# Attention scores and maxima on row groups of the array, and one maximum reduction over two banks

## The chip, the cores and the metric

One Trainium2 chip, eight cores, one program on all of them. Each core holds one sequence of 1024 tokens and computes everything that its own 256 output tokens need; the cores exchange nothing. The metric is the device time of the slowest core in microseconds.

## The reference, cut to what matters

Input `x` is (2, 1024, 288). A rotation by a conditioned orthogonal matrix comes first, then three transformer blocks: a mixture of four experts (phase 1), a block with normalised queries and keys (phase 2), a plain block (phase 3). The change touches only their attention:

```
qkv = modulate(ln(x)) @ W_qkv + b            # 16 heads of 18
s   = einsum("qd,kd->qk", q, k) * 18**-0.5   # 1024 x 1024 per head
o   = softmax(s) @ v
```

The softmax subtracts each query's maximum ahead of the exponential. Phases 1 and 2 compute all 1024 queries, phase 3 only the core's own 256.

## The kernel before, in words

`attention` runs once per block. Heads are taken four at a time (a quad, four of them); each head stands at a 32-partition offset, 18 of the 32 rows in use. The projection of a quad gives `qh` and `kh`, the high parts of a two-part split of the float32 values, and `ql`, `kl`, the low parts. For exact scores, DMAs stack three blocks of 18 rows (hi, lo, hi against hi, hi, lo) and a row with the negative maximum into `qr` and `kr`: heads 0 and 1 of a pair at partitions 0 and 64 of the same 128. `qr` has zeros everywhere but at its own head's 55 rows, so the other head's keys in the same `kr` count for nothing, and the matmul runs over 128 rows (L1180).

The work goes in halves g of 512 queries (eight halves in phases 1 and 2, four of 256 queries in phase 3). One half is eight steps, one for each tile of 128 keys. A step is: scores of heads 0 and 1, then of 2 and 3 (`scores`, L1169 on, for the step ahead), the exponentials of both pairs on ScalarE (L894), and `weigh` (L1194), four matmuls on 32 columns each, float32, which the profile shows as eight. So the queries' maxima must be known ahead: for each half, 32 "max" tasks (L1155, 16 of them at L1149 in phase 3) multiply 128 queries of one head by 512 keys with high parts only, VectorE reduces each bank (L1029) into `mx`, takes the larger of the two key halves into `top` (L1042), TensorE turns `top` ("turn", L1158), VectorE negates it (L1033), and SyncE copies it into the rows of `qr` (`maxima`, L804). In phases 1 and 2 the maxima take their queries from `qz`, which holds each head's rows alone with zeros around, filled by SyncE (`alone`, L817).

`Plan` writes the order of all this by hand at build time. It has one list of tasks ahead of the first step (`opening`) and one list per step; the maxima of half g + 1 are spread over the steps of half g, four per step from 3 steps ahead of its start, and projections of the next quad stand between them. TensorE does a step's scores of the first pair, a third of its tasks, the second pair, a third, `weigh`, and the last third. With four maxima in a step that is one, one and two. Each task that writes PSUM takes the next bank of a ring, seven banks in the opening, three (`RING`) in the steps; the engines walk the same list, and TensorE waits for the reader of a bank's last user before it writes it. TensorE's queue runs in order, so a wait for a bank holds back what stands behind it. The four banks of `psS` hold the scores; there too TensorE waits for ScalarE.

## Time and profile before

| | |
|---|---|
| median of three runs | 1542.67 us (1542.55 to 1545.51) |
| span of the profiled execution, slowest core | 1538.1 us |
| around that span, against the median | 4.6 us |
| spans of the cores | 1516.7 to 1538.1 us |
| busy: TensorE, its weight loads | 1293.9 us (84%), 874.4 us (57%) |
| busy: VectorE, ScalarE, GpSimd | 892.4, 666.6, 290.2 us |
| VectorE's maxima (L1029) in it | 520 + 56 reductions, 332.6 + 35.3 us |

Times are microseconds unless marked ns; PE is TensorE's matmuls, PEld its weight loads, DVE VectorE, ACT ScalarE, POOL GpSimd, SP SyncE. A matmul's duration holds its way through the array, so in a stream they overlap, and the distance from start to start tells the pace. The granted clock is a share of 2.4 GHz.

### The profile page before, as it was taken

The numbers are of one execution on the slowest core, as the hardware profiler recorded it, in microseconds if no ns is written. First come the engines' busy times: TensorE is split into PE (matmuls) and PEld (weight loads), VectorE is DVE, ScalarE is ACT, GpSimd is POOL, SyncE is SP. The second block draws the span as 40 slices with busy tenths as digits, with TensorE's granted clock in tenths as the row PEclk, the third lists the DMA queues.
The fourth block names the chain that finished last, engine by engine and source line by source line (L and its number), as shares of the span: only waits on it lengthen the run. The fifth ranks groups of instructions, "written<-read, shape, count | busy, mean of one in ns | idle before, by whom it ended". The sixth has DMA issues, their size and how long they took to land. (4 is left out here: it accounts for less than half of the span.)

```text
span 1538.1 us, 20284 instructions; the slowest of 8 cores (1516.7 to 1538.1 us)
## 1 busy us (share of the span) xinstructions
PE 1293.9 (84%) x7383; PEld 874.4 (57%) x7383; DVE 892.4 (58%) x2026; ACT 666.6 (43%) x1066; POOL 290.2 (19%) x246
## 2 busy tenths in 40 slices
PE   4778867899999977879899868999999956959895
PEld 1333436555555457778799755655555445956454
DVE  4777858576767253664633566565657345372624
ACT  2333315255556623222233343456565633344463
POOL 1001007000020022450500141101010021047313
PEclk9999968899999977877779888899999977989897
DMA  7212100111202033202000002020202031003120
GB/s 197 71 43 64 36 1 13 43 37 39 53 5 51 1 101 143 81 0 82 1 0 1 1 0 55 4 53 4 52 4 52 1 108 62 1 1 73 45 87 30
DMA packets 21434, 65.26 MB, mean 42 GB/s; under 512 B 6890, under 2 KB 10946, under 8 KB 19416
## 3 DMA queue, kind: packets, MB, share of 16 engines
q1 hardware_dynamic: 19032, 60.43, 13.8%
q0 software_dynamic: 2304, 3.54, 1.0%
q8 instruction: 59, 0.97, 0.3%
q14 instruction: 39, 0.32, 0.1%
HBM read 42.54 MB, written 0.33 MB: 28 GB/s over the span
## 5 line engine op out<-in xcount | busy, mean ns | idle before, releaser
L1029 DVE TENSOR_REDUCE a_stats<-a_psM 128x1 f32<-128x512 f32 x520 | 332.6, 684 | 131.2 <-PE a_psM L1155 114.4
L894 ACT ACTIVATE a_shared<-a_psS 128x1024 f32<-128x1024 f32 (+1 forms) x320 | 285.6, 937 | 209.6 <-PE a_psS L1180 208.9
L1180 PE MATMUL a_psS<-a_qr,a_kr 128*128 128x512 f32 (+1 forms) x640 | 191.7, 391 | 4.7 <-DMA a_qr<-a_mh 3.6
L1669 DVE TENSOR_TENSOR g_gl<-g_g,g_gh 128x512 fp32r<-128x512 f32 (+1 forms) x99 | 79.6, 805 | 197.8 <-ACT g_g L1637 197.6
L1155 PE MATMUL a_psM<-a_kh,a_qz 128*128 128x512 f32 x469 | 180.2, 429 | 8.2 <-ACT a_t L955 4.2
L1194 PE MATMUL a_psO<-a_shared,a_v 128*32 128x512 f32 (+1 forms) x1280 | 159.8, 572 | 1.0 <-ACT a_shared L894 1.0
L1155 PEld LDWEIGHTS a_psM<-a_kh,a_qz 128*128 128x128 f32 x469 | 82.7, 190 | 114.4 <-DVE a_stats L1029 85.5
L1180 PEld LDWEIGHTS a_psS<-a_qr,a_kr 128*128 128x128 f32 x640 | 115.2, 194 | 47.6 <-ACT a_shared L894 19.4
L1636 ACT ACTIVATE g_gh<-g_psU,f_b1e 128x512 fp32r<-128x512 f32 (+1 forms) x63 | 41.5, 659 | 127.8 <-PE g_psU L1698 127.7
L1713 PE MATMUL g_psA<-f_W2H,g_gh 128*128 128x288 f32 x234 | 73.1, 313 | 14.6 <-DVE g_gl L1669 7.7
L449 PE MATMUL r_psR<-r_A,r_sel 128*128 128x288 f32 (+42 forms) x128 | 43.9, 425 | 46.3 <-DVE r_A L355 39.0
L278 ACT ACTIVATE r_scr<-r_psR 64x288 f32<-64x288 f32 (+31 forms) x64 | 24.4, 382 | 119.4 <-PE r_psR L449 119.4
L1713 PE MATMUL g_psA<-f_W2L,g_gh 128*128 128x288 f32 x234 | 72.5, 310 | 0.0
L1713 PE MATMUL g_psA<-f_W2H,g_gl 128*128 128x288 f32 x234 | 72.5, 310 | 0.0
L458 PE MATMUL r_psZ<-r_wc,r_silu 96*1 96x387 f32 x144 | 57.8, 491 | 7.3 <-DMA r_bc<-in_b_cond 7.3
L1636 ACT ACTIVATE g_gh<-g_psU,g_b1e 128x512 fp32r<-128x512 f32 x36 | 24.8, 689 | 89.6 <-PE g_psU L1698 89.6
L1451 PE MATMUL p_ps<-early_wp,room 128*128 128x288 f32 x144 | 48.3, 504 | 12.2 <-DVE early_wp L1369 8.8
L1713 PEld LDWEIGHTS g_psA<-f_W2H,g_gh 128*128 128x128 f32 x234 | 47.8, 204 | 18.7 <-DVE g_gl L1669 9.1
L1376 POOL TENSOR_TENSOR f_W1L<-f_raw,f_W1H 128x2304 fp32r<-128x2304 f32 x3 | 15.8, 5257 | 210.4 <-ACT f_W L1475 210.4
L1194 PEld LDWEIGHTS a_psO<-a_shared,a_v 128*32 128x32 f32 x1280 | 25.6, 109 | 51.3 <-issue 39.1
L1698 PE MATMUL g_psU<-f_XH,f_W1H 128*128 128x512 f32 (+1 forms) x126 | 42.6, 424 | 13.8 <-ACTq L1626 13.8
L1713 PE MATMUL g_psA<-g_W2H,g_gh 128*128 128x288 f32 x144 | 45.0, 312 | 9.7 <-DVE g_gl L1669 9.7
(323 smaller groups left out, 2543.8 us busy)
## 6 DMA issues: line engine op xcount, KB each, us to landing
r_wc<-in_w_cond SPq DMA_DIRECT2D x8, 1306.1 KB
f_raw<-in_w SPq DMA_DIRECT2D x5, 1728.0 KB, 9.3
f_raw<-in_w SPq DMA_DIRECT2D x6, 1296.0 KB, 12.0
room<-in_wqkv SPq DMA_DIRECT2D x3, 2304.0 KB, 10.4
a_qr<-a_qh SPq DMA_DIRECT2D x64, 72.0 KB
a_kr<-a_kh SPq DMA_DIRECT2D x64, 72.0 KB
a_qz<-a_qh SPq DMA_DIRECT2D x64, 36.0 KB
a_qr<-a_ql SPq DMA_DIRECT2D x32, 72.0 KB
```

The lines of the kernel that those rows point to most:

```text
L449: pe.matmul(psR[:, s:W], sel[:, :], A[:, s:W], start=True, stop=True).then_inc(row, 1)
L458: r = pe.matmul(psZ[0:NB, (p + c) % 2, 0:CC], silu[:, f, :], wc[:, p, f, c * CC:(c + 1) * CC], start=(f == 0), stop=(f == 2))
L894: act.activation(probs[kt % 2][:, 2 * pr:2 * pr + 2, :], psS[:, 2 * pr:2 * pr + 2, 0:QW], ACT.Exp, scale=SCALE).then_inc(ex, 1)
L1029: r = dve.tensor_reduce(mx[:, e // CPB, e % CPB:e % CPB + 1], ps, AX, ALU.max)
L1155: r = pe.matmul(ps, qz[:, h, t * P:(t + 1) * P], kh[unit % 2][:, keys], start=True, stop=True)
L1180: r = pe.matmul(psS[:, h, 0:QW], kr[n % STACKS][:, h // 2, kt * P:(kt + 1) * P], qr[n % STACKS][:, h, half * QW:(half + 1) * QW], start=Tr ...
L1194: r = pe.matmul(psO[HP * h:HP * (h + 1), 0:QW], v[:, kt, n * P + HP * h:n * P + HP * (h + 1)], probs[kt % 2][:, h, :], start=(kt == 0), st ...
L1451: r = pe.matmul(ps[:, n % 4, 0:C], o, wpg[:, q, :], start=(q == 0), stop=(q == QUADS - 1))
L1636: act.activation(gh[:, g % GS, :], psU[:, g % GS, 0:ch], func, bias=bias)
L1669: dve.tensor_tensor(gl[:, g % GS, :], g32[:, g % GS, :], gh[:, g % GS, :].bitcast(F32), ALU.subtract).then_inc(glow, 1)
L1698: r = pe.matmul(psU[:, g % GS, 0:ch], lhs, rhs, start=(a == 0), stop=(a == len(terms) - 1))
L1713: r = pe.matmul(psA[:, t, 0:C], lhs[:, h % GS, cols], rhs[e % 2][:, kt, :], start=(kt == 0 and a == 0), stop=(kt == KT - 1 and a == 2))
```

## The change

Scores run on 55 rows, from partition 0 or 64, instead of 128; maxima on 32 rows of `qh` and `kh`, from partition 0, 32, 64 or 96 (in phase 3 on 54 rows of `qr` and `kr`). Nothing needs zeros around a head any more: `qz`, its copies, its semaphores and the fills go, and `qr` keeps two heads in one plane. `qh` gets two buffers. The order of the maxima is turned: the head is the innermost index (`max_tile`), so neighbours in the order use neighbouring row groups. The planner marks two maxima that follow each other directly, in banks 0 and 1 or 1 and 2 of the ring (in the opening also within the next four banks), as a pair; VectorE waits for both and reduces both banks with one instruction of two results, then releases both.

```
@@ -548,6 +548,7 @@
...
         self.numbers, self.index, self.bank_user, self.banks = [0, 0], {}, [], []
+        self.paired, self.latest = {}, None
         self.ring, self.last_in = RING + 4, {}
@@ -633,6 +634,11 @@
...
             self.last_in[bank] = use
+        if kind == "max":
+            self.paired[n, e] = "alone"
+            if self.latest == (n, e - 1) and self.paired[self.latest] == "alone" and bank not in (0, RING) and self.banks[use - 1][0] == bank - 1:
+                self.paired[self.latest], self.paired[n, e] = "first", "second"
+        self.latest = (n, e) if kind == "max" else None
         return kind, n, e, at, use
@@ -652,6 +658,7 @@
...
     MROW = 3 * HD
+    rows_of = lambda h, n: slice(64 * (h % 2), 64 * (h % 2) + n)
     f = lambda ap: ap.bitcast(F32)
@@ -676,17 +683,16 @@
...
         t32 = None if norm else sb("t32", [P, SLOTS, CH])
-        qh = [sb(f"qh{i}", [P, queries], F32R) for i in range(STAGE)]
+        qh = [sb(f"qh{i}", [P, queries], F32R) for i in range(2)]
         ql = [sb(f"ql{i}", [P, queries], F32R) for i in range(STAGE)]
...
         kl = [sb(f"kl{i}", [P, SEQ], F32R) for i in range(STAGE)]
-        qz = None if few else sb("qz", [P, 4, QW], F32R)
-        qr = [sb(f"qr{i}", [P, 4, queries], F32R) for i in range(STACKS)]
+        qr = [sb(f"qr{i}", [P, 2, queries], F32R) for i in range(STACKS)]
         kr = [sb(f"kr{i}", [P, 2, SEQ], F32R) for i in range(STACKS)]
...
         bv = kr[1][rows_v, 1, 0:QUADS * P] if norm else sb("bv", [HP + 1, QUADS * P], F32R)[:, :]
-        mx = stats[:, :, :].rearrange("p t s -> p (t s)")[:, 0:4 * TPW * CPB].rearrange("p (t c) -> p t c", c=CPB)
+        mx = stats[:, :, :].rearrange("p t s -> p (t s)")[:, 0:4 * TPW * CPB]
         top = sb("top", [P, 4 * TPW])
@@ -705,12 +711,11 @@
...
             sem(n) for n in ("small", "w_hi", "w_lo", "wv_lo", "stat", "mv", "std", "rstd", "xn"))
...
         qr_in = [sem(f"qr_in{i}") for i in range(STACKS)]
...
         m_in = [sem(f"m_in{i}") for i in range(STACKS * HALVES)]
-        z_in = [sem(f"z_in{h}") for h in range(4)]
         block = ph.enter_context(nc.Block())
@@ -718,11 +723,16 @@
...
         
+        def max_tile(e):
+
+            pair, h = divmod(e, 4)
+            return h, pair // CPB, pair % CPB
+
         def staged(n, j, high):
...
             if kind == "q":
-                t = (qh if high else ql)[n % STAGE]
+                t = qh[n % 2] if high else ql[n % STAGE]
             else:
@@ -731,6 +741,11 @@
...
             return psM[:, b, :] if b < RING else psS[:, b - RING, :]
+
+        def two_banks(use):
+
+            b = plan.banks[use][0]
+            return psM[:, b:b + 2, :] if b < RING else psS[:, b - RING:b - RING + 2, :]
 
@@ -759,23 +774,23 @@
...
             else:
-                eng.wait_ge(ones_ok, 2 * (n + 1))
-
-        def stack_rows(eng, n, stacks, per_head, blocks, done):
+                eng.wait_ge(ones_ok, n + 1)
+
+        def stack_rows(eng, n, stacks, blocks, done):
 
...
                     at = 64 * (h % 2) + HD * a
-                    eng.dma_start(f(stacks[n % STACKS][at:at + HD, h // (2 // per_head), :]), f(src[HP * h:HP * h + HD, :])).then_inc(
+                    eng.dma_start(f(stacks[n % STACKS][at:at + HD, h // 2, :]), f(src[HP * h:HP * h + HD, :])).then_inc(
                         done[n % STACKS], 16)
...
         def stack_queries(eng, n):
-            hi, lo = qh[n % STAGE], ql[n % STAGE]
-            stack_rows(eng, n, qr, 2, (hi, lo, hi), qr_in)
+            hi, lo = qh[n % 2], ql[n % STAGE]
+            stack_rows(eng, n, qr, (hi, lo, hi), qr_in)
 
...
             hi, lo = kh[n % 2], kl[n % STAGE]
-            stack_rows(eng, n, kr, 1, (hi, hi, lo), kr_in)
+            stack_rows(eng, n, kr, (hi, hi, lo), kr_in)
 
@@ -801,20 +816,8 @@
...
                     row = 64 * (h % 2) + MROW
-                    sp.dma_start(f(qr[n % STACKS][row:row + 1, h, half * QW:(half + 1) * QW]).rearrange("o (t c) -> o t c", c=P),
+                    sp.dma_start(f(qr[n % STACKS][row:row + 1, h // 2, half * QW:(half + 1) * QW]).rearrange("o (t c) -> o t c", c=P),
                                  f(mh[h * TPW:(h + 1) * TPW, :])).then_inc(m_in[g % (STACKS * HALVES)], 16)
-
-            def alone(g):
-
-                n, half = divmod(g, HALVES)
-                if g == 0:
-                    sp.wait_ge(zeros_ok, 1)
-                wait_high(sp, n, half)
-                for h in range(4):
-                    if g:
-                        after(sp, "max", g - 1, (h + 1) * CPB * TPW - 1)
-                    head = slice(HP * h, HP * h + HD)
-                    sp.dma_start(f(qz[head, h, :]), f(qh[0][head, half * QW:(half + 1) * QW])).then_inc(z_in[h], 16)
 
@@ -836,15 +839,11 @@
...
             else:
-                alone(0)
                 rows(0)
-                alone(1)
                 maxima(0)
                 for n in range(1, QUADS):
-                    alone(2 * n)
                     maxima(2 * n - 1)
                     rows(n)
-                    alone(2 * n + 1)
                     maxima(2 * n)
@@ -852,13 +851,10 @@
...
         def _(pool):
-            if not few:
-                pool.memset(f(qz[:, :, :]), 0.0).then_inc(zeros_ok, 1)
             low_weights(pool, w_lo, 0)
...
                 for i in (range(STACKS) if n == 0 else ()) if norm else range(n, min(n + 1, STACKS)):
-                    pool.memset(f(qr[i][:, :, :]), 0.0).then_inc(ones_ok, 1)
                     pool.memset(f(kr[i][:, :, :]), 1.0).then_inc(ones_ok, 1)
@@ -904,12 +900,7 @@
...
                 kind, c, w = TILES_QK[j]
-                if kind == "q" and n >= STAGE:
-                    if not few:
-                        for h in range(4):
-                            act.wait_ge(z_in[h], 16 * ((n - 1) * HALVES + c + 1))
-                    wait_stacked(act, n - STAGE)
-                elif n >= 2:
+                if n >= 2:
                     wait_stacked(act, n - 2)
@@ -1001,10 +992,11 @@
...
                 kind, n, e, at, use = task
-                if kind in BY_ACT:
+                if kind in BY_ACT or plan.paired.get((n, e)) == "second" and kind == "max":
                     return
+                both = kind == "max" and plan.paired[n, e] == "first"
                 if use is not None:
-                    dve.wait_ge(filled, use + 1)
+                    dve.wait_ge(filled, use + (2 if both else 1))
                     ps = bank(use)
@@ -1026,7 +1018,7 @@
...
                         dve.wait_ge(comb, n)
-                    r = dve.tensor_reduce(mx[:, e // CPB, e % CPB:e % CPB + 1], ps, AX, ALU.max)
+                    r = dve.tensor_reduce(mx[:, e:e + (2 if both else 1)], two_banks(use) if both else ps, AX, ALU.max)
                 elif kind == "turn":
@@ -1036,17 +1028,18 @@
...
                     r = dve.tensor_tensor(oT[:, unit, half * QW:(half + 1) * QW], u[:, 0:QW], ps[:, 0:QW], ALU.mult)
-                r.then_inc(dve_served, 1)
-                if kind == "max" and e == NMX - 1:
-                    dve.wait_ge(dve_served, at + 1)
-                    dve.tensor_tensor(top[:, :], mx[:, :, 0], mx[:, :, 1], ALU.max).then_inc(comb, 1)
+                r.then_inc(dve_served, 2 if both else 1)
+                if kind == "max" and e + both == NMX - 1:
+                    dve.wait_ge(dve_served, at + 1 + both)
+                    by_keys = mx.rearrange("p (t c h) -> p c h t", c=CPB, h=4)
+                    dve.tensor_tensor(top[:, :].rearrange("p (h t) -> p h t", h=4), by_keys[:, 0], by_keys[:, 1], ALU.max).then_inc(comb, 1)
 
...
                 if norm:
-                    dve.wait_ge(ones_ok, 4)
+                    dve.wait_ge(ones_ok, 2)
                 dve.memset(f(bv), 0.0).then_inc(one_ok, 1)
@@ -1141,18 +1134,18 @@
...
                     unit, half = divmod(n, HALVES)
-                    h, t, c = e // (CPB * TPW), e // CPB % TPW, e % CPB
+                    h, t, c = max_tile(e)
                     tokens, keys = slice(half * QW + t * P, half * QW + (t + 1) * P), slice(c * CH, (c + 1) * CH)
...
                             wait_stacked(pe, unit)
-                        r = pe.matmul(ps, qr[unit][:, h, tokens], kr[unit][:, h // 2, keys], start=True, stop=True)
+                        rows = rows_of(h, MROW)
+                        r = pe.matmul(ps, qr[unit][rows, h // 2, tokens], kr[unit][rows, h // 2, keys], start=True, stop=True)
                     else:
...
                             wait_high(pe, unit, NT - 1)
-                        if t == 0 and c == 0:
-                            pe.wait_ge(z_in[h], 16 * (n + 1))
-                        r = pe.matmul(ps, qz[:, h, t * P:(t + 1) * P], kh[unit % 2][:, keys], start=True, stop=True)
+                        rows = slice(HP * h, HP * (h + 1))
+                        r = pe.matmul(ps, qh[unit % 2][rows, tokens], kh[unit % 2][rows, keys], start=True, stop=True)
                 elif kind == "turn":
@@ -1177,8 +1170,9 @@
...
                         after(pe, *plan.bank_user[plan.opened[RING + h]])
-                    r = pe.matmul(psS[:, h, 0:QW], kr[n % STACKS][:, h // 2, kt * P:(kt + 1) * P],
-                                  qr[n % STACKS][:, h, half * QW:(half + 1) * QW], start=True, stop=True)
+                    rows = rows_of(h, MROW + 1)
+                    r = pe.matmul(psS[:, h, 0:QW], kr[n % STACKS][rows, h // 2, kt * P:(kt + 1) * P],
+                                  qr[n % STACKS][rows, h // 2, half * QW:(half + 1) * QW], start=True, stop=True)
                 r.then_inc(sc, 1)
```

## Rows read from the trace of the kernel before

**Rows 1.** Busy time by stretch: the three attention phases. Stretch, length, busy (instructions) of engines, clock, DMA.
```profile
305.30:537.30 232.00, 219.61 (x1337) 118.75 (x1340) 147.39 (x245) 138.58 (x154) 15.48 (x11) 1.00 0.12 31
980.20:1234.10 253.90, 242.19 (x1739) 135.97 (x1742) 155.45 (x260) 156.44 (x178) 15.22 (x12) 0.97 0.11 26
1430.60:1489.30 58.70, 55.60 (x465) 32.51 (x464) 31.23 (x54) 33.56 (x63) 7.35 (x11) 0.93 0.23 65
```

**Rows 2.** Timeline of a plain step: start, duration, engine, line, operation, count, idle before.
```profile
422.39 0.16 PEld L1194 LDWEIGHTS a_psO<-a_shared,a_v 128*32 128x32 f32 x8 [0.37 <-ACT a_shared L894]
422.39 1.06 PE L1194 MATMUL a_psO<-a_shared,a_v 128*32 128x512 f32 x8
423.39 0.74 PE L1155 MATMUL a_psM<-a_kh,a_qz 128*128 128x512 f32 x2
423.93 2.48 DVE L1029 TENSOR_REDUCE a_stats<-a_psM 128x1 f32<-128x512 f32 x4 [0.38 <-PE a_psM L1155]
423.97 0.63 PE L1180 MATMUL a_psS<-a_qr,a_kr 128*128 128x512 f32 x2
424.44 0.40 PE L1155 MATMUL a_psM<-a_kh,a_qz 128*128 128x512 f32 x1
424.64 1.94 ACT L894 ACTIVATE a_shared<-a_psS 128x1024 f32<-128x1024 f32 x2 [1.36 <-PE a_psS L1180]
425.13 0.40 PE L1155 MATMUL a_psM<-a_kh,a_qz 128*128 128x512 f32 x1
425.45 1.07 PE L1194 MATMUL a_psO<-a_shared,a_v 128*32 128x512 f32 x8
```

**Rows 3.** Groups by shape, whole span: count, busy, mean ns, idle before.
```profile
L1029 DVE TENSOR_REDUCE a_stats<-a_psM 128x1 f32<-128x512 f32 x520 | 332.6, 684 | 131.2 <-PE a_psM L1155 114.4 <-PE a_psM L1149 15.5
L894 ACT ACTIVATE a_shared<-a_psS 128x1024 f32<-128x1024 f32 x256 | 250.1, 1022 | 178.5 <-PE a_psS L1180 178.3
```

**Rows 4.** Waits in the first phase: us in total, times, longest.
```profile
POOL a_ql L868 <- ACT a_t L955: 105.8, 4, 47.5
DVE a_stats L1029 <- PE a_psM L1155: 55.6, 73, 2.2
PEld a_psM L1155 <- DVE a_stats L1029: 41.8, 53, 0.8
```

**Rows 5.** Timelines of TensorE and its weight loads around the bias row of 33 rows.
```profile
303.39 0.39 PE L1087 MATMUL a_psM<-a_W,a_X 128*128 128x512 f32 x1
303.71 0.50 PE L1132 MATMUL a_psM<-a_bv,a_one 33*128 33x512 f32 x1
304.14 0.73 PE L1180 MATMUL a_psS<-a_qr,a_kr 128*128 128x512 f32 x2
...
303.71 0.18 PEld L1132 LDWEIGHTS a_psM<-a_bv,a_one 33*128 33x128 f32 x1 [0.35 <-issue]
304.14 0.30 PEld L1180 LDWEIGHTS a_psS<-a_qr,a_kr 128*128 128x128 f32 x2 [0.25 <-issue]
```

**Rows 6.** Groups by shape: a VectorE operation over 1024 elements.
```profile
L1012 DVE TENSOR_TENSOR a_XL<-a_shared,a_XH 128x1024 fp32r<-128x1024 f32 x6 | 7.3, 1219 | 11.5 <-ACT a_X L926 11.5
```

**Rows 7.** Timeline of a step behind the last maximum of the first phase.
```profile
517.69 1.94 ACT L894 ACTIVATE a_shared<-a_psS 128x1024 f32<-128x1024 f32 x2 [0.35 <-PE a_psS L1180]
518.05 1.06 PE L1194 MATMUL a_psO<-a_shared,a_v 128*32 128x512 f32 x8
520.34 1.07 PE L1194 MATMUL a_psO<-a_shared,a_v 128*32 128x512 f32 x8
```

**Rows 8.** Timeline and busy time by stretch where the granted clock is low, and one where not.
```profile
1044.74 5.10 PE L1138 MATMUL a_psM<-blocks,a_sq 128*128 128x4 f32 x32
1051.25 1.94 PE L1194 MATMUL a_psO<-a_shared,a_v 128*32 128x512 f32 x8
...
1049.00:1056.00 7.00, 6.23 (x22) 3.15 (x22) 1.37 (x3) 3.72 (x5) 0.00 (x0) 0.67 0.00 0
100.00:200.00 100.00, 84.14 (x369) 38.19 (x369) 79.17 (x414) 37.72 (x142) 10.27 (x35) 1.00 0.16 41
```

**Rows 9.** Waits of SyncE's queue, whole span.
```profile
SPq L817 <- DVE a_stats L1029: 148.4, 33, 11.6
```

More of the change, by code:

```diff
@@ L635, in task @@
             self.last_in[bank] = use
+        if kind == "max":
+            self.paired[n, e] = "alone"
+            if self.latest == (n, e - 1) and self.paired[self.latest] == "alone" and bank not in (0, RING) and self.banks[use - 1][0] == bank - 1:
+                self.paired[self.latest], self.paired[n, e] = "first", "second"
+        self.latest = (n, e) if kind == "max" else None
         return kind, n, e, at, use
@@ L678, in attention @@
         t32 = None if norm else sb("t32", [P, SLOTS, CH])
-        qh = [sb(f"qh{i}", [P, queries], F32R) for i in range(STAGE)]
+        qh = [sb(f"qh{i}", [P, queries], F32R) for i in range(2)]
         ql = [sb(f"ql{i}", [P, queries], F32R) for i in range(STAGE)]
@@ L712, in attention @@
         m_in = [sem(f"m_in{i}") for i in range(STACKS * HALVES)]
-        z_in = [sem(f"z_in{h}") for h in range(4)]
         block = ph.enter_context(nc.Block())
@@ L906, in stage_free @@
                 kind, c, w = TILES_QK[j]
-                if kind == "q" and n >= STAGE:
-                    if not few:
-                        for h in range(4):
-                            act.wait_ge(z_in[h], 16 * ((n - 1) * HALVES + c + 1))
-                    wait_stacked(act, n - STAGE)
-                elif n >= 2:
+                if n >= 2:
                     wait_stacked(act, n - 2)
@@ L1003, in serve @@
                 kind, n, e, at, use = task
-                if kind in BY_ACT:
+                if kind in BY_ACT or plan.paired.get((n, e)) == "second" and kind == "max":
                     return
+                both = kind == "max" and plan.paired[n, e] == "first"
                 if use is not None:
-                    dve.wait_ge(filled, use + 1)
+                    dve.wait_ge(filled, use + (2 if both else 1))
                     ps = bank(use)
@@ L1152, in fill @@
                             wait_high(pe, unit, NT - 1)
[L1153 to L1155 removed]
+                        rows = slice(HP * h, HP * (h + 1))
+                        r = pe.matmul(ps, qh[unit % 2][rows, tokens], kh[unit % 2][rows, keys], start=True, stop=True)
                 elif kind == "turn":
```

76 lines of the change are left out of this document (33 added, 43 removed).

## The prediction

> **What bounds the kernel now.** I read the stretches first, then one step in order of time, the groups by shape, and the waits. The change touches only the three attention phases: from the first to the last weighing they take 232.0, 253.9 and 58.7 us of a span of 1538.1 [rows 1]. In the first two, eight query halves of eight steps each run: 64 steps a phase. A plain step goes from the weighing matmuls (W) at 422.39 to those at 425.45: 3.06 us [rows 2]. TensorE does W, two maximum matmuls (M M), a pair of scores (S), M, S, M. W takes 1.00 to the next weight load, and the eight others start some 0.23 apart: 425.13 + 0.33 is the next W. TensorE is idle nowhere in it. VectorE reduces four banks in 2.48 and ScalarE takes its two exponentials in 1.94 [rows 2], both under 3.06; VectorE waits 55.6 us for the maxima in the first phase [rows 4]. TensorE's order is the bound, VectorE the next. The loads waiting for VectorE at 0.8 us each [rows 4] are loads that stand behind W and would wait for it anyway: 422.39 to 423.39.
>
> **Row groups: what a change of tiling costs.** The trace has one kind of matmul on fewer rows in this phase, the bias row on 33. The matmul ahead of it starts at 303.39, its load only at 303.71 (0.32 later instead of being fetched ahead), and the load behind it at 304.14, 0.43 later again [rows 5]. So a matmul or group alone in its tiling costs 0.43 from load to load: load 0.11, stream 0.21, emptying the array 0.11. Inside a run of one tiling it costs 0.23. W shows the same at both its edges. The new order in a plain step is W on 128 rows and 32 columns, M M on 32 rows, S on 64, M on 32, S on 64, M on 32: six changes of tiling where there were two. The Trainium skill's page TensorEngine Tiling (Array Packing), section Tiling Modes, says that a change of mode, not of tile, drains the engine, and lists 64-row and 32-row tilings as separate configurations. The trace agrees between 128 and 33 rows, and shows no change between 64 and 32; by the rule the sum below stands, without it rival B does.
>
> **Row groups: what side by side saves.** No row shows two row groups at work together. Column groups do: the eight W matmuls, on four column groups, run in 1.06, with all eight loads inside 0.16 [rows 2]. I take a pair of scores, or M M on neighbouring heads, as one stream of 0.21; the other end is no overlap (rival C). The Trainium skill's page TensorE: Matmul & The Clock Gate, section Part 3, gives 3.07 times the rate for four row tiles; that no run here shows, and the sum takes overlap by the columns' row.
>
> With both, each of the five groups behind W costs 0.43: 1.00 + 5 x 0.43 = 3.15 against 3.06. The pair of scores gains 2 x 0.23 - 0.43 = 0.03, a lone M loses 0.20. So TensorE gets nothing from the row groups where maxima and scores alternate.
>
> **One reduction for two banks.** Four reductions in a row take 2.48, the last 0.68, so they follow each other at 0.60 [rows 2, 3]. Two banks in one are between 1.13 (0.60 and 512 more elements at the pace of the 1024-wide difference, whose 1219 ns [rows 6] bound it from above) and 1.22; I take 1.20 until release. VectorE gains under 0.1 us per pair, and it isn't the bound. Counted by the new rule over the planner's order, the phases have 83, 82 and 19 pairs. The ring has three banks, so a pair is banks 0 and 1 with 2 alone, but where a projection stands between (10 of the first phase's 69 pairs in steps, on 1 and 2). Of the 69, 25 have nothing between them, 24 a pair of scores, and 20 the weighing. There the first bank, which is now reduced beside W, waits filled until the second is filled behind W, and stays taken until both are reduced. The matmul three places on needs that bank, and TensorE's queue stands behind it: the next scores, the next W, and by them ScalarE's exponentials.
>
> Worked out from W's start, with a bank ready 0.54 after its group's load (423.39 to 423.93 [rows 2]), a pair 1.20 and a single 0.62; the pattern repeats after three steps (12 maxima, four rounds of the ring):
> Step A, banks (0 1), 2, 0: M M at 1.00, reduced 1.54 to 2.74; S 1.43; M 1.86, reduced 2.74 to 3.36; S 2.29; M wants bank 0 at 2.72, gets it at 2.74, end 3.17.
> Step B, banks (1 2), 0, 1: M M at 1.00; the pair of A's last and B's first is reduced 1.54 to 2.74, so M for bank 0, due at 1.86, waits 0.88; then S 3.17, M 3.60, end 4.03.
> Step C, banks (2 0), 1, 2: B's last pair is filled 0.11 after C's W began and holds bank 0 until 1.31; that M is late by 0.31, so S 1.74, M 2.17, S 2.60, M 3.03, end 3.46.
> Together 10.66 against 9.18: 0.49 a step. The maxima fill 53 of the 64 steps (7 halves at one per bank, ending in step 52): 26 us a phase. Beside it: sums and projection tiles on 128 rows now stand between other tilings, some 16 more visits at 0.2 = +3; the 10 steps behind the last maximum, 2.29 now (518.05 to 520.34), lose some of their 0.35 above the two exponentials' 1.94 [rows 7], 0.15 each = -1.5; the opening, whose ring has seven banks, gains 14 pairs x 0.08 = -1. That is +26.5 a phase, +53 for two.
> The third phase (256 queries) has scores and maxima both on 64 rows, so no changes are added; at most 32 x 2 x 0.125 = -8 from its scores, at most 19 x 0.5 = +9 from held banks. I take 0.
>
> **What goes and costs nothing.** The copies into qz, with SyncE's waits for the maxima (148.4 us in all [rows 9]), were issued ahead of use; no row of TensorE's waits names them. At most 2 us at a phase's start are in it, which I take as 0. GpSimd's zero fills go, while it waits over 100 us for staged tiles in the first phase [rows 4]. The second qh takes a wait from ScalarE that costs nothing as long as stacks are copied in time. The order of heads changes only what the last tree step reads.
>
> **Sum.** The profiled span is 1538.1; the median of the runs is 1542.67, 4.6 us around the span, which the change leaves alone. 1538.1 + 53 + 4.6 = 1595.7; I say 1595.
>
> **Rivals.** A, the forecast: mode changes drain, groups overlap, pairs hold banks. 0.50.
> B: 64 and 32 rows change without emptying. Then M M, S, M, S, M run at 0.23 apart, and the step would be 1.00 + 0.11 + 5 x 0.23 + 0.11 = 2.37. The held banks give most back: the same walk makes 3.1, 3.6 and 2.6 for the three steps, 9.3 against 9.18, so with projections -5 to +15 in all, 1538 to 1558, middle 1548. For it: nothing but the absence of a row. 0.15.
> C: no overlap, or loads of two groups one after the other (0.11 each). Groups of two cost 0.54 to 0.66: three per step, +0.3 to +0.7 over A, partly inside the waits for banks: 1615 to 1650. 0.15.
> D: the clock falls to 1.2 GHz for a part of the phases, as TensorE now waits and empties more. For it: behind 5.10 us of four-column matmuls the granted clock is 0.67 over 1049 to 1056, and W took 1.94 instead of 1.06; against it: over 100 to 200 us it is 1.00 though TensorE is idle 16 of the 100 [rows 2, 8]. Each tenth of the 106 steps at 1.2 GHz adds some 2 us x 10.6 = 21 us to A, so 1620 to 1700. 0.06.
> E, the other side: faster. Scores and maxima overlap across sizes too, and the hold matters only through the ring itself. A round is then 1.20 + 0.54 + what lies between the pair, 0, 0.23, 0.23 and 1.00 in three steps: 8.4 against 9.18, -0.26 a step, -27 for 106 steps, with -8 of the third phase and the ends 1505. It decides where TensorE reaches the bank when it's freed; each step's W stands against that. 0.09. That nothing moves (holds and savings cancel): 0.05.
>
> **Numbers.** A's own range is 1570 to 1620. Range: 1545 to 1645, which leaves out E, the lower half of B, most of D and the top of C. About 0.2% (3 us) is what a measurement here tells from no change. Faster 0.12 (E, a part of B), same 0.07, slower 0.81.
>
> **What would show it.** A plain step of 3.0 to 4.1 in a pattern of three; loads of maxima and scores 0.43 apart instead of 0.23; the two matmuls of a pair starting within 0.02 to 0.11 of each other; reductions of 128x1024 at 1.2; maximum loads waiting for VectorE 0.3 and 0.9 outside W; VectorE's busy time down by under 20 us; clock 1.00 in the first phase. Groups 0.23 apart across sizes make B or E right; starts 0.23 apart in a pair make C; a first phase under 232 us makes the forecast wrong.

## The result, and the profile after

The changed kernel takes 1831.57 us (median of 6 runs, 1823.84 to 1862.55); the kernel before, run beside it, 1544.09. The ratio is 1.1877 [1.181, 1.1944]. The forecast was slower, 1595, by 53 us; it became slower by 287. The direction held and the size didn't: 1832 lies far above the range of 1545 to 1645.

Every ratio below is taken against the kernel before on the same chip in the same session, since its own median lay between 1533 and 1544 from session to session. The medians are over all runs, the ratios only over the fast ones, without those in which the cores of a die had a lower clock and took some per cent longer.

The page of the changed kernel (its span, the busy time of the engines, and the granted clock in 40 slices):

```profile
span 1823.0 us, 20106 instructions; the slowest of 8 cores (1807.1 to 1823.0 us)
...
PE 1542.6 (85%) x7383; PEld 879.8 (48%) x7383; DVE 882.1 (48%) x1842; ACT 674.6 (37%) x1066; POOL 268.2 (15%) x236
...
PEclk9999787556565577777799887565576577888777
```

TensorE runs as many instructions as before (7383) and is busy 249 us longer (1293.9 to 1542.6). VectorE is busy 10.3 us less, in 184 fewer instructions. The clock row shows two long troughs at 5 and 6 (one 7 in the second), in slices 8 to 14 and 26 to 32 of 45.6 us each. They lie on the first two attention phases. The same stretches as [rows 1], first weighing to last, with the same columns:

```profile
303.60:681.40 377.80, 349.28 (x1340) 128.66 (x1332) 146.84 (x176) 142.51 (x154) 15.28 (x11) 0.59 0.07 17
1119.00:1504.20 385.20, 355.60 (x1742) 144.72 (x1734) 154.54 (x191) 160.13 (x178) 15.26 (x12) 0.62 0.06 15
1707.30:1775.30 68.00, 62.84 (x480) 29.57 (x472) 29.80 (x41) 34.31 (x64) 6.54 (x9) 0.68 0.19 55
```

Against 232.0, 253.9 and 58.7 that is +145.8, +131.3 and +9.3: 286.4 together, against the 284.9 us by which the span grew, so all of it. And the clock, the last column but two, is 0.59, 0.62 and 0.68 instead of 1.00, 0.97 and 0.93. TensorE isn't idle there: 349.28 of 377.80 us in the first phase. A plain step, to hold against [rows 2]:

```profile
450.29 0.20 PEld L1188 LDWEIGHTS a_psO<-a_shared,a_v 128*32 128x32 f32 x8 [0.44 <-issue]
450.29 1.94 PE L1188 MATMUL a_psO<-a_shared,a_v 128*32 128x512 f32 x8
...
452.16 0.28 PEld L1148 LDWEIGHTS a_psM<-a_kh,a_qh 32*128 32x128 f32 x2 [1.66 <-DVE a_stats L1021]
452.16 0.79 PE L1148 MATMUL a_psM<-a_kh,a_qh 32*128 32x512 f32 x2
452.88 0.29 PEld L1174 LDWEIGHTS a_psS<-a_qr,a_kr 55*128 55x128 f32 x2 [0.44 <-issue]
452.88 0.79 PE L1174 MATMUL a_psS<-a_qr,a_kr 55*128 55x512 f32 x2
453.09 2.03 DVE L1021 TENSOR_REDUCE a_stats<-a_psM 128x2 f32<-128x1024 f32 x2 [0.82 <-PE a_psM L1148]
...
453.60 0.79 PE L1148 MATMUL a_psM<-a_kh,a_qh 32*128 32x512 f32 x1
...
454.32 0.80 PE L1174 MATMUL a_psS<-a_qr,a_kr 55*128 55x512 f32 x2
...
455.05 0.79 PE L1148 MATMUL a_psM<-a_kh,a_qh 32*128 32x512 f32 x1
...
455.77 1.94 PE L1188 MATMUL a_psO<-a_shared,a_v 128*32 128x512 f32 x8
```

Everything that the forecast said of the order is there. Six changes of tiling; five groups behind W, evenly 0.72 apart (452.16, 452.88, 453.60, 454.32, 455.05, 455.77); two matmuls of a pair inside one 0.79. But each piece has the length of the 1.2 GHz level: W 1.94 (1.06 in [rows 2]), a group 0.72 instead of 0.43. The step is 1.87 + 5 x 0.72 = 5.47 us, and 5.47 is the commonest step of both phases; where VectorE still holds a bank it is 0.73 longer, 6.20. VectorE's groups by shape, and two waits of the first phase:

```profile
L1021 DVE TENSOR_REDUCE a_stats<-a_psM 128x2 f32<-128x1024 f32 x163 | 199.4, 1223 | 270.2 <-PE a_psM L1148 251.3 <-PE a_psM L1143 17.6 <-PE a_psS L1148 1.0
```

```profile
DVE a_stats L1021 <- PE a_psM L1148: 188.8, 106, 5.9
...
PEld a_psM L1148 <- DVE a_stats L1021: 49.8, 39, 1.7
```

A reduction of two banks takes 1223 ns (684 for one in [rows 3]). VectorE now waits 188.8 us for maxima where it waited 55.6 [rows 4]: the bound is TensorE, at half its pace.

### The profile page after: what moved, and what is told of

It is laid out like the page before. It is cut to its first block and busy times, and to the rows that moved or that the text cites. A ratio compares the mean times of both kernels' runs of the same rounds, so it can differ in the third digit from the quotient of the medians.

```text
span 1823.0 us, 20106 instructions; the slowest of 8 cores (1807.1 to 1823.0 us)
## 1 busy us (share of the span) xinstructions
PE 1542.6 (85%) x7383; PEld 879.8 (48%) x7383; DVE 882.1 (48%) x1842; ACT 674.6 (37%) x1066; POOL 268.2 (15%) x236
## 5 line engine op out<-in xcount | busy, mean ns | idle before, releaser
L1021 DVE TENSOR_REDUCE a_stats<-a_psM 128x2 f32<-128x1024 f32 (+1 forms) x357 | 327.5, 932 | 380.8 <-PE a_psM L1148 345.1
L890 ACT ACTIVATE a_shared<-a_psS 128x1024 f32<-128x1024 f32 (+1 forms) x320 | 293.3, 940 | 452.4 <-PE a_psS L1174 451.8
L1148 PE MATMUL a_psM<-a_kh,a_qh 32*128 32x512 f32 x469 | 245.7, 708 | 34.1 <-DVE a_stats L1021 30.0
L1188 PE MATMUL a_psO<-a_shared,a_v 128*32 128x512 f32 (+1 forms) x1280 | 239.3, 834 | 1.1 <-ACT a_shared L890 1.1
L1148 PEld LDWEIGHTS a_psM<-a_kh,a_qh 32*128 32x128 f32 x469 | 88.6, 255 | 275.6 <-issue 157.1
L1174 PE MATMUL a_psS<-a_qr,a_kr 55*128 55x512 f32 (+1 forms) x640 | 206.9, 640 | 10.0 <-DMA a_qr<-a_mh 3.6
L1663 DVE TENSOR_TENSOR g_gl<-g_g,g_gh 128x512 fp32r<-128x512 f32 (+1 forms) x99 | 88.2, 894 | 191.6 <-ACT g_g L1631 191.4
L1174 PEld LDWEIGHTS a_psS<-a_qr,a_kr 55*128 55x128 f32 x640 | 83.4, 255 | 119.8 <-issue 78.3
L1188 PEld LDWEIGHTS a_psO<-a_shared,a_v 128*32 128x32 f32 x1280 | 30.3, 130 | 59.9 <-issue 53.6
L864 POOL TENSOR_TENSOR a_ql<-a_sq,a_qh 128x512 fp32r<-128x512 f32 x8 | 10.1, 1274 | 293.7 <-ACT a_sq L946 293.7
## 6 DMA issues: line engine op xcount, KB each, us to landing
f_raw<-in_w SPq DMA_DIRECT2D x6, 1296.0 KB, 12.5
```

Source lines behind the costliest of these rows:

```text
L890: act.activation(probs[kt % 2][:, 2 * pr:2 * pr + 2, :], psS[:, 2 * pr:2 * pr + 2, 0:QW], ACT.Exp, scale=SCALE).then_inc(ex, 1)
L1021: r = dve.tensor_reduce(mx[:, e:e + (2 if both else 1)], two_banks(use) if both else ps, AX, ALU.max)
L1148: r = pe.matmul(ps, qh[unit % 2][rows, tokens], kh[unit % 2][rows, keys], start=True, stop=True)
L1174: r = pe.matmul(psS[:, h, 0:QW], kr[n % STACKS][rows, h // 2, kt * P:(kt + 1) * P], qr[n % STACKS][rows, h // 2, half * QW:(half + 1) * QW ...
L1188: r = pe.matmul(psO[HP * h:HP * (h + 1), 0:QW], v[:, kt, n * P + HP * h:n * P + HP * (h + 1)], probs[kt % 2][:, h, :], start=(kt == 0), st ...
L1663: dve.tensor_tensor(gl[:, g % GS, :], g32[:, g % GS, :], gh[:, g % GS, :].bitcast(F32), ALU.subtract).then_inc(glow, 1)
```

## The experiments

Three theories of why the clock is down. **H**: the banks held for a paired reduction make TensorE wait, and the waits bring the clock down. **T**: it is the emptying of the array at each change of tiling. **R**: it is the few rows on which the matmuls work. The clock and the phases below are read as in [rows 1], on the slowest core; "steps" are the times from one W to the next.

**The pairs alone** (before, with the paired reduction and nothing else):

```
-                dve.wait_ge(filled, use + 1)
+                dve.wait_ge(filled, use + (2 if both else 1))
...
-                r = dve.tensor_reduce(mx[:, e // CPB, e % CPB:e % CPB + 1], ps, AX, ALU.max)
+                r = dve.tensor_reduce(mx2[:, e:e + (2 if both else 1)], two_banks(use) if both else ps, AX, ALU.max)
```

> The kernel before with the pairs alone: every matmul stays on 128 rows, the head order and the copies stay, only VectorE's maxima are reduced two banks at a time by the planner's rule. Theory H (the banks held by pairs make TensorE wait, and these waits bring the clock down): the waits for VectorE come as walked in the prediction, three plain steps of 3.3, 3.9 and 3.05 us, and the granted clock of the first phase falls well under 1.00, total over 1650. Theory T (the changes of tiling, at which the array empties, bring it down) and theory R (matmuls on few rows bring it down): the same waits, 0.35 us a step for 106 steps, so about 1580, and the clock stays at 1.00.

Measured: 1603.51, ratio 1.0445 [1.0404, 1.0487], +70 us. The first phase, and the hold in its timeline:

```profile
306.10:572.80 266.70, 232.34 (x1340) 117.55 (x1339) 144.03 (x176) 139.96 (x154) 15.50 (x11) 0.99 0.11 27
```

```profile
433.87 1.82 DVE L1042 TENSOR_REDUCE a_stats<-a_psM 128x2 f32<-128x1024 f32 x2 [1.21 <-PE a_psM L1168]
...
435.14 0.19 PEld L1168 LDWEIGHTS a_psM<-a_kh,a_qz 128*128 128x128 f32 x1 [1.13 <-DVE a_stats L1042]
435.14 0.50 PE L1168 MATMUL a_psM<-a_kh,a_qz 128*128 128x512 f32 x1 [0.69 <-DVE a_stats L1042]
```

The load for a maximum waits 1.13 us and the array is empty for 0.69 of it, until VectorE has reduced both banks of the pair: the mechanism of the forecast. The clock stays at 0.99, so H falls as the whole cause: on full rows, holds make a step longer and don't slow the clock. VectorE's busy time falls by 5.3 us (892.4 to 887.1). But the holds cost more than was walked. The walk for 128 rows gave 3.3, 3.9 and 3.05 for three steps; the trace has 3.27, 4.01 and 3.55. So +0.55 a step, not +0.35: 31 to 35 us a phase, not 19.

**The row groups without the pairs** (after, no pair ever formed: `self.paired[...]` stays "alone"):

```
-            if self.latest == (n, e - 1) and self.paired[self.latest] == "alone" and ...
+            if self.latest == (n, e - 1) and False and self.paired[self.latest] == "alone" and ...
```

> The changed kernel with no pair marked: row groups, head order and buffers as changed, each bank reduced alone. Theory H: the clock of the first phase comes back to 1.00, plain steps of 3.15, total about 1550 to 1560. Theories T and R: the clock stays where it is, plain steps of 5.47 in nearly all cases instead of 5.47 and 6.20, total 1790 to 1825.

Measured: 1726.83, ratio 1.1249 [1.1187, 1.1312], +193 us, with the held banks gone. Its first phase, and one step where the clock was full for a moment:

```profile
304.20:644.60 340.40, 327.46 (x1338) 122.60 (x1340) 152.92 (x245) 141.94 (x154) 15.34 (x11) 0.63 0.08 19
```

```profile
1354.53 1.06 PE L1188 MATMUL a_psO<-a_shared,a_v 128*32 128x512 f32 x8
1355.53 0.50 PE L1148 MATMUL a_psM<-a_kh,a_qh 32*128 32x512 f32 x2
1355.96 0.50 PE L1174 MATMUL a_psS<-a_qr,a_kr 55*128 55x512 f32 x2
1356.39 0.49 PE L1148 MATMUL a_psM<-a_kh,a_qh 32*128 32x512 f32 x1
...
1357.66 1.06 PE L1188 MATMUL a_psO<-a_shared,a_v 128*32 128x512 f32 x8
```

1.00, then groups 0.43 apart, 3.13 for the step: to a hundredth or two the 3.15 of the forecast. TensorE is busy 327 of 340 us and the clock is 0.63. The total lies between what H (1550 to 1560) and what T and R (1790 to 1825) gave, with the clock where T and R have it. The step of 3.13 comes only in ones and twos, behind steps that hold other matmuls on all 128 rows (a projection, or a half's sums and their spreading); then the clock drops and steps of 5.47 follow.

**The few-row matmuls issued twice** (the kernel without pairs; each maximum of the first two phases and each pair of scores is computed twice, which is extra work):

```
+                        pe.matmul(ps, qh[unit % 2][rows, tokens], kh[unit % 2][rows, keys], start=True, stop=True)
                         r = pe.matmul(ps, qh[unit % 2][rows, tokens], kh[unit % 2][rows, keys], start=True, stop=True)
...
-                for h in (2 * pr, 2 * pr + 1):
+                for i, h in enumerate((2 * pr, 2 * pr + 1) * 2):
```

> The changed kernel without pairs, and every maximum matmul of phases 1 and 2 and every pair of scores is issued twice in a row in the same tiling (the second writes the same values again; extra work). The changes of tiling stay 6 in a plain step, but the array streams more between them. Theory T: the clock comes back to 1.00 and a plain step takes 1.00 + 5 x 0.43 + about 6 x 0.23 = 4.5 us, first phase about 310, total 1680 to 1740, under the changed kernel's 1832 though it does more. Theory R: the clock stays at 0.5 in most of the phase, a plain step takes 1.87 + 5 x 0.72 + 6 x 0.43 = 8.0, total over 2000.

Measured: 1936.0 in one run; the first phase:

```profile
305.50:728.50 423.00, 412.84 (x1801) 168.24 (x1803) 154.52 (x245) 143.56 (x154) 15.37 (x11) 0.65 0.06 15
```

The number of changes is the same, but twice as long is streamed between them, and still the clock is 0.65 (0.60 to 0.65 over the cores, 0.62 to 0.66 without the doubling). T in its strict form, in which longer streaming between the changes brings the clock back, falls. The total lies between the forecasts (1680 to 1740 by T, over 2000 by R). Steps are 4.31 at full clock and 7.61 at half.

**Changes of tiling on full rows** (before, with a 4-column matmul on 32 rows in front of each pair of scores and each run of maxima, again extra work):

```
+                        if not again:
+                            pe.matmul(ps[:, 0:4], kh[unit % 2][0:HP, 0:P], kh[unit % 2][0:HP, 0:4], start=True, stop=True)
...
+                    if h % 2 == 0 and not few:
+                        pe.matmul(psS[:, h, 0:4], kr[n % STACKS][0:HP, h // 2, 0:P], kr[n % STACKS][0:HP, h // 2, 0:4], start=True, stop=True)
```

> The kernel before (128 rows, zeros around a head, no pairs), with a matmul of 32 rows and 4 columns ahead of each pair of scores and of each maximum that does not follow a maximum, in phases 1 and 2: five visits to another tiling in a plain step, each emptying the array twice; all real work is on 128 rows. Its output is overwritten by the matmul behind it. Each visit costs some 0.42 us at full clock (the bias row's 0.43 and 0.2 less its own stream of 0.21). Theory T: the clock falls as in the changed kernel, steps of 8 to 9 us, total over 2100. Theory R: the clock stays at 1.00, plain steps of 3.06 + 5 x 0.42 = 5.2, first phase near 380, total about 1800 to 1850.

Measured: 1798.63 in one run; the first phase:

```profile
303.80:669.00 365.20, 354.95 (x1620) 179.10 (x1621) 153.99 (x245) 143.46 (x154) 15.34 (x11) 0.87 0.08 20
```

With ten or more changes a step the clock is 0.87 (0.86 to 0.94 over the cores). It dips for one to six steps at a time, most often from the step of a turn on, and comes back; it doesn't stay down. A plain step is 4.83 at full clock and 8.26 at half. Both forecasts missed on the clock (down as in the changed kernel by T, 1.00 by R), R by less. So changes of tiling matter somewhat, and full rows bear many more of them than few rows bear.

**One operand kind at a time.** Before, with the scores on 55 rows of row groups and the maxima left on 128:

```
-                    r = pe.matmul(psS[:, h, 0:QW], kr[n % STACKS][:, h // 2, ...], qr[n % STACKS][:, h, ...], ...)
+                    rows = rows_of(h, MROW + 1)
+                    r = pe.matmul(psS[:, h, 0:QW], kr[n % STACKS][rows, h // 2, ...], qr[n % STACKS][rows, h, ...], ...)
```

> The kernel before with one part: scores on 55 rows from partition 0 or 64; maxima stay on 128 rows with zeros around a head, in the old order, without pairs. Six changes of tiling in a plain step of phases 1 and 2. At 2.4 GHz the step is 1.00 + 0.66 (two maxima) + 4 x 0.43 = 3.38, at 1.2 GHz 1.87 + 1.15 + 4 x 0.72 = 5.9. Theory T (the emptying at changes of tiling brings the clock down): falls as without pairs, first phase about 340. Theory R (matmuls on few rows bring it down): the maxima, half the matmuls, keep all rows, so the clock falls less or not at all: first phase 250 to 290, total 1580 to 1650.

and with the maxima on 32 rows and the scores left on 128:

```
-                        r = pe.matmul(ps, qz[:, h, t * P:(t + 1) * P], kh[unit % 2][:, keys], start=True, stop=True)
+                        rows = slice(HP * h, HP * h + HP)
+                        r = pe.matmul(ps, qz[rows, h, t * P:(t + 1) * P], kh[unit % 2][rows, keys], start=True, stop=True)
```

> The kernel before with the other part: maxima of phases 1 and 2 on the 32 rows of their head in the copy and in the keys; scores on 128 rows with zeros, old order, no pairs. Also six changes of tiling. At 2.4 GHz the step is 1.00 + 0.66 (two maxima of one head, one after the other) + 2 x 0.66 (two scores) + 2 x 0.43 = 3.84, at 1.2 GHz some 1.87 + 3 x 1.15 + 2 x 0.72 = 6.8. Theory T: like the scores alone, a fall of the clock in most of the phase. Theory R: these are the matmuls on the fewest rows, but the scores keep all rows: clock 0.8 to 1.0, first phase 270 to 330, total 1620 to 1740.

Measured: scores alone 1616.35, ratio 1.0442 [1.0325, 1.0559]; maxima alone 1705.06, ratio 1.1015 [1.089, 1.114]. The scores-alone kernel's first and third phase:

```profile
306.90:562.40 255.50, 242.32 (x1340) 99.09 (x1332) 149.91 (x245) 138.07 (x154) 15.40 (x11) 0.95 0.11 28
...
1477.10:1568.60 91.50, 89.76 (x476) 37.92 (x478) 32.06 (x54) 34.58 (x63) 6.95 (x10) 0.52 0.15 41
```

and the maxima-alone kernel's first:

```profile
310.10:626.00 315.90, 304.90 (x1340) 128.57 (x1332) 152.86 (x245) 143.09 (x154) 15.39 (x11) 0.81 0.10 23
```

The price of a change stands in both: full-clock steps of 3.38 with the scores and 3.83 with the maxima, 3.38 and 3.84 by adding 0.43 per lone group. On top, the clock: 0.95 with the scores few-rowed, 0.81 with the maxima, 0.63 with both, each with six changes a step. Both totals lie where R had them, 1580 to 1650 and 1620 to 1740. And the scores alone put the third phase at 0.52, where before it is 0.93 [rows 1].

**Fewer changes at the same rows** (the kernel without pairs, both pairs of scores next to each other, so M M, four scores, M M behind W: four changes instead of six):

```
-                cuts = [len(step) * a // 3 for a in range(4)]
+                cuts = [0, 0, len(step) // 2, len(step)]
```

> The changed kernel without pairs and with another order in the step: both pairs of scores together, half of the step's tasks, the weighing, the other half. A plain step has four changes of tiling instead of six: W, M M, S S, M M. At 2.4 GHz TensorE needs 1.00 + 0.43 + 0.66 + 0.43 = 2.5, ScalarE's loop (both scores, both exponentials) 0.5 + 1.94 + 0.2 = 2.65, VectorE 2.48. At 1.2 GHz it is 1.87 + 0.72 + 1.15 + 0.72 = 4.5. Theory T: fewer changes, the clock stays up, first phase about 205, total about 1500. Theory R: rows are as few as before, so the clock falls, steps of 4.5, first phase about 290, total 1640 to 1680.

Measured: 1589.95, ratio 1.027 [1.0158, 1.0382]; first phase:

```profile
305.50:555.10 249.60, 233.89 (x1338) 93.87 (x1341) 146.92 (x245) 136.84 (x153) 15.32 (x11) 0.85 0.11 25
```

Against the kernel before in the same session it is 47 us longer, where the kernel without pairs was 193: steps are 2.70 at full clock (3.14 with six changes), and the clock is 0.85 instead of 0.63. It lies between T (about 1500) and R (1640 to 1680). The edit also puts four scores side by side, so the number of changes isn't the only thing that it alters.

**64 rows for both** (before, with the maxima on 64 rows, two heads' width, and the scores on 55: one tiling, so only W's two changes are left; the third phase on 54 and 55 rows as in the changed kernel):

```
-                        r = pe.matmul(ps, qz[:, h, t * P:(t + 1) * P], kh[unit % 2][:, keys], start=True, stop=True)
+                        rows = slice(64 * (h // 2), 64 * (h // 2) + 64)
+                        r = pe.matmul(ps, qz[rows, h, t * P:(t + 1) * P], kh[unit % 2][rows, keys], start=True, stop=True)
...
```

> The kernel before, with every maximum on 64 rows (its copy with zeros for the other head of the half) and scores on 55, so that maxima and scores have one tiling: two changes in a plain step, as before the change. No pairs, old order, phase 3 on 54 and 55 rows. At 2.4 GHz TensorE needs 1.00 + 0.11 + 6 x 0.23 + 0.11 = 2.6 (two maxima of one head follow each other, two scores go side by side), VectorE 2.48; at 1.2 GHz 1.87 + 0.2 + 6 x 0.43 + 0.2 = 4.8. Theory T: the clock stays at 1.00, steps of 2.6 to 2.8, first phase about 205 to 215, total 1480 to 1510, faster than the kernel before. Theory R: the clock falls without any added change of tiling, first phase about 300, total over 1640. This is the run that tells the two apart.

Measured: 1552.94, ratio 1.008 [1.003, 1.013]. First and third phase, and a step of the third:

```profile
305.30:530.00 224.70, 209.58 (x1340) 98.42 (x1333) 146.57 (x245) 137.63 (x154) 15.46 (x11) 0.95 0.14 32
...
1419.00:1497.70 78.70, 77.49 (x468) 36.37 (x469) 31.64 (x55) 33.84 (x63) 6.66 (x10) 0.50 0.19 48
```

```profile
1435.47 1.08 PE L1198 MATMUL a_psO<-a_shared,a_v 128*32 128x256 f32 x8
1436.48 0.79 PE L1151 MATMUL a_psM<-a_kr,a_qr 54*128 54x512 f32 x1
1436.48 1.22 PE L1184 MATMUL a_psS<-a_qr,a_kr 55*128 55x256 f32 x4
1437.50 0.62 PE L1151 MATMUL a_psM<-a_kr,a_qr 54*128 54x512 f32 x1
1438.06 1.08 PE L1198 MATMUL a_psO<-a_shared,a_v 128*32 128x256 f32 x8
```

The first phase is shorter than before (224.7 against 232.0; plain steps 2.70 against 3.06) at a clock of 0.95. What eats it is the third: 0.50 from end to end, on all eight cores, 78.7 us against 58.7, with no change of tiling added. So neither T (1480 to 1510) nor R (over 1640, with the clock down in the first phase) was borne out.

**The same, third phase left on 128 rows:**

```
-                        rows = rows_of(h, MROW)
+                        rows = slice(0, P)
...
-                    rows = rows_of(h, MROW + 1)
+                    rows = slice(0, P) if few else rows_of(h, MROW + 1)
```

> Maxima and scores of phases 1 and 2 in one tiling of 64 rows, phase 3 on 128 rows as in the kernel before. If few rows alone brought phase 3 to a clock of 0.50 and to 78.7 us in the run with 64 rows in all phases, it is back at 59 and above 0.9 here, and the total is 1553 - 20 = about 1530: below the kernel before by 0.5 to 1.2%. If phase 3 was slow by something else (its state, the clock behind phase 2), it stays near 79 and the total at 1550.

Measured: 1527.75 against 1536.25, ratio 0.9938 [0.9921, 0.9956]. It beats both kernels. All three phases:

```profile
306.30:531.10 224.80, 209.69 (x1338) 98.46 (x1340) 146.74 (x245) 137.97 (x154) 15.44 (x11) 0.95 0.13 32
969.10:1213.70 244.60, 229.69 (x1739) 113.83 (x1742) 155.42 (x260) 155.60 (x178) 15.21 (x12) 0.94 0.11 27
1419.60:1475.70 56.10, 52.61 (x465) 30.78 (x464) 31.23 (x55) 33.66 (x63) 7.67 (x12) 0.99 0.22 69
```

**The turn later.** In the 64-row kernels the clock dips mostly at and behind the steps with a turn, where TensorE stands. Moving the turn about one step on (phases one and two), in that kernel and in the one before:

```
+                at += not self.few and t[0] == "turn"
                 (shift[at] if at >= 0 else opening).append(t)
```

(and within its step the turn is put behind two thirds of the other tiles).

> The same later turn on 64 rows in phases 1 and 2. In the run with 64 rows the clock fell only in steps at and behind a turn (4.1 to 5.1 us instead of 2.7). If TensorE's wait there lets it fall, the clock stays at 1.00 in the first phase, which takes about 205, and the total is 1530 - 14 for the waits - 10 for the dips = about 1505, faster than either change alone. If the fall has another cause, it is 1515 or more with dips left.

> The kernel before on 128 rows with the turn of the maxima (phases 1 and 2) moved by about one step, behind three maxima of the next half, so that TensorE does not wait for the last reduction: 14 waits of 1.08 to 1.36 us go. About -14 us, 1520 to 1532, clock unchanged; no more than that, since nothing falls here behind a turn.

Measured: 1526.36, ratio 0.9936 [0.9915, 0.9957], with the 64 rows; 1533.81, ratio 0.9981 [0.9969, 0.9994], on the kernel before. Both missed what was hoped for. The kernel before with the later turn:

```profile
303.20:535.20 232.00, 222.39 (x1337) 119.05 (x1340) 147.23 (x245) 138.98 (x154) 15.53 (x11) 0.99 0.13 31
```

232.00, as without it: the turn's own step goes from 4.39 to 3.49, but the step two later takes some 0.4 more than its 3.04 (once 1.0), and one step, which waits for a late copy of the maxima into `qr`, takes 4.82 instead of 2.12. In the 64-row kernel the first phase is 221.7 on core 5 (clock 0.98) against 224.8 on the slowest core without it, on cores 0 and 1 it is 237, with a stretch at a granted clock of 0.81 in the profiled execution. The intervals of the two 64-row kernels lie on each other.

**The third phase's scores twice** (the first 64-row kernel; extra work in the third phase alone):

```
-                for h in (2 * pr, 2 * pr + 1):
+                for i, h in enumerate((2 * pr, 2 * pr + 1) * (2 if few else 1)):
```

> 64-row tilings in all phases, as in the run where phase 3 took 78.7 us at a clock of 0.50, and in phase 3 each pair of scores is issued twice in a row (heads 0, 1, 0, 1; extra work), so that TensorE streams scores as long as the kernel before does on 128 rows, with 110 rows at work. Theory R, for phase 3: what TensorE has at work on few rows is too little, and longer streaming of them brings it back: clock above 0.8, 58 to 65 us although more is done, total 1530 to 1540. Theory R in its strict form (any matmul on few rows, however long, does not hold the clock): clock 0.50, phase 3 over 79, total 1555 or more.

Measured: 1555.85 in two runs, without a ratio to the kernel before. What is read is the phase:

```profile
1421.40:1505.10 83.70, 82.49 (x585) 46.82 (x584) 31.71 (x54) 33.90 (x63) 6.60 (x10) 0.57 0.15 45
```

The clock stays at 0.50 for the first 22 steps and comes back only in the last part, where the maxima are done and pairs of scores run side by side back to back. Streaming more on few rows doesn't by itself bring it back, as R in its strict form had it (over 79 us, 1555 or more).

**What R can't say.** Few rows don't always mean a low clock. The kernel without pairs has the same 54 and 55 rows in its third phase as the 64-row kernel, and there the clock returns (0.85 or 0.86 on six of the eight cores, 0.81 and 0.71 on the others). Its steps, the clock rising within them:

```profile
1622.90:1677.20 54.30, 51.69 (x465) 25.33 (x464) 30.75 (x55) 33.85 (x63) 6.67 (x10) 0.85 0.22 70
```

```profile
1636.21 1.08 PE L1188 MATMUL a_psO<-a_shared,a_v 128*32 128x256 f32 x8
1637.22 0.79 PE L1143 MATMUL a_psM<-a_kr,a_qr 54*128 54x512 f32 x1
1637.23 1.00 PE L1174 MATMUL a_psS<-a_qr,a_kr 55*128 55x256 f32 x3
...
1638.38 1.00 PE L1188 MATMUL a_psO<-a_shared,a_v 128*32 128x256 f32 x8
1639.31 0.50 PE L1143 MATMUL a_psM<-a_kr,a_qr 54*128 54x512 f32 x1
```

The order of heads differs, a step is 2.17 instead of 2.59 at half clock because more of it lies side by side, and W goes from 1.08 to 1.00 as the clock rises inside it. Whether it is that density that brings the clock back was not tried by itself, but a run above speaks against it. The third phase of the kernel with four changes a step, on its slowest core:

```profile
1466.50:1537.60 71.10, 67.76 (x482) 32.98 (x480) 30.89 (x55) 34.14 (x64) 6.33 (x9) 0.57 0.18 52
```

Its plain steps at half clock are the same to a hundredth: 2.17 long, and counted from W's start a maximum at 1.01, three scores from 1.02, a maximum at 1.61 and a score at 1.82. There the clock stays at 0.50 through four such steps in a row (steps 5 to 8), on all eight cores, while in the kernel without pairs it rises after two of them on six cores and after five or more on the other two. So the order within the step doesn't settle it alone.

## Why the prediction was wrong, step by step

Right, by their numbers:
- TensorE's order is the bound, and a change of tiling empties the array between any two of 128, 64 and 32 rows. A group alone in its tiling costs 0.43 at full clock: 1355.53, 1355.96, 1356.39 in the kernel without pairs, as in [rows 5]. The Trainium skill's TensorEngine Tiling (Array Packing), Tiling Modes, says so of the mode; these traces agree between 64 and 32 rows too. Rival B falls: its step would have been 2.37.
- Two row groups work together: x2 in 0.50 at full clock, 0.79 at half. Rival C falls. The Trainium skill's TensorE: Matmul & The Clock Gate, Part 3, describes this overlap, and the trace agrees.
- So the plain step of the row groups: 3.15 forecast, 3.13 to 3.14 measured wherever the clock was full.
- A paired reduction 1.20 forecast, 1.223 measured; VectorE busy 10.3 us less (under 20 forecast). The removed copies and zero fills brought no time that any view shows.

Wrong:
- **The clock was carried over from the old order.** The sum took every term at full clock. The forecast asked for "clock 1.00 in the first phase"; it is 0.59. This step holds most of the miss: the row groups without the pairs cost 193 us, of which the 0.08 a plain step at full clock (3.14 against 3.06) is 8. Rival D named it, but missed it in two ways. Its chance, 0.06, rested on a stretch that kept 1.00 though TensorE was idle 16 us in 100 [rows 8]; but idle time isn't what the change altered: it altered the rows and the changes of tiling. On these too the stretch was no warning. Of the 367 matmuls that start in it, 205 are on 128 rows, 89 on 96 and 73 on 64, with 94 changes of shape in the 100 us; the row groups have 32 rows among theirs and six changes in 3.15 us, about twice as many per microsecond. And its price stopped at 1700, half of the steps, while most steps of both phases run at 1.2 GHz. The measured 5.47 - 3.14 = 2.33 a step, over all 106 steps, would have put it at 1595 + 247 = 1842. That it lies near the 1832 measured is partly chance: some of the steps ran at full clock, and those with a projection lost more than 2.33.
- **The held banks were too cheap.** Right mechanism, wrong size: walked for 128 rows they cost 0.35 a step, and alone they measured 0.55 (+70 us in all, two phases of 31 to 35). The walk missed on the third step of the pattern, 3.55 instead of 3.05.
- **The two were added at full clock.** Each against the kernel before in its session, the changed kernel is 287 us longer and the one without pairs 193: the pairs cost 94 us there, more than the 70 that they cost alone. In the first phase the difference is 37 us. Twelve steps are some 0.73 longer than their like without pairs, 9 us: that is the holds. The rest stands in steps that ran at full clock there and don't here: the third to sixth of the fourth half took 3.96, 3.14, 4.48 and 5.14 without pairs, and take 4.91, 5.46, 6.94 and 5.47. The clock of that phase is 0.58 to 0.60 over the cores against 0.62 to 0.66. So H, which falls on full rows, keeps a share on few ones.
- **The third phase taken as 0** is +9.3, at clock 0.68. It was priced with no change of tiling added, and none was needed to lose the clock.

The cause, as far as the runs carry it. Clock of the first phase: full rows with two changes a step 1.00, 64 and 55 rows with two 0.95, full rows with ten or more 0.87, 32 and 55 rows with four 0.85, with six 0.63; and with six changes 0.95 where only the scores have few rows, 0.81 where only the maxima do. In this phase neither few rows nor changes alone bring it to 0.63; both together do. In the third phase few rows with no added change are enough for 0.50 throughout in one kernel and not in another, and the same plain step ran for a long time at 0.50 on some cores and came back on others. Few rows and changes both also leave less of the array at work in a microsecond; whether one quantity of that kind stands behind both was not tried, and a stretch with 64 and 96 rows and about one change a microsecond kept 1.00 in the kernel before [rows 8]. What the chip measures to decide between its two levels is not settled by these runs.

## What to carry to other kernels

A rearrangement of TensorE's work can change the clock at which all of it runs, and that here outweighed every term that the walk through the order gave: price the new order at both levels before believing either. In this kernel row groups paid where matmuls of one tiling stayed together and full rows were kept elsewhere: maxima on 64 rows beside scores on 55, with the third phase left alone, were 0.6% faster, while 32 rows beside 55 made it 12.5% slower, and 18.8% with the pairs. And merging two reductions on an engine that isn't the bound makes it hold two banks in a ring of three: 4.5% slower for 5 us less busy time.

## What the runs showed of the hardware

- The granted clock of a phase with TensorE busy 96% (327.46 of 340.40 us) was 0.63, with it busy 95% (219.61 of 232.00 [rows 1]) 1.00. The Trainium skill's TensorE: Matmul & The Clock Gate, Part 1, has activity release the throttle; here the busy time of the profile doesn't tell the two apart.
- Weight loads of two row groups also run together, and a maximum on 64 rows and a score on 55 overlap where their groups differ. In the 64-row kernel:

```profile
400.79 0.18 PEld L1158 LDWEIGHTS a_psM<-a_kh,a_qz 64*128 64x128 f32 x1 [0.84 <-DVE a_stats L1030]
400.79 0.49 PE L1158 MATMUL a_psM<-a_kh,a_qz 64*128 64x512 f32 x1
400.80 0.18 PEld L1184 LDWEIGHTS a_psS<-a_qr,a_kr 55*128 55x128 f32 x1
400.80 0.49 PE L1184 MATMUL a_psS<-a_qr,a_kr 55*128 55x512 f32 x1
```

- A group alone in its tiling takes 0.43 us from start to start at full clock and 0.72 at half; inside a run of one tiling a matmul took 0.23 at full [rows 2].
